# All five engine programs of a spectral token tower in another written-out order

### Which function is being tuned?

```python
h = layer_norm(x @ fc0_w + fc0_b, ln0_g, ln0_b)         # 128 images, 64 x 64, 32 channels
for i in range(4):
    x_ft = jnp.fft.rfft2(x)                             # of h, channels first
    out_ft[:, :, :12, :12] = einsum('bixy,ioxy->boxy', x_ft[:, :, :12, :12], w1)
    out_ft[:, :, -12:, :12] = einsum('bixy,ioxy->boxy', x_ft[:, :, -12:, :12], w2)
    x1 = jnp.fft.irfft2(out_ft, s=(64, 64))
    x2 = einsum('bchw,oc->bohw', h, conv_w[i]) + conv_b[i]
    h = layer_norm(x1 + x2, ln_g[i], ln_b[i])
    if i < 3:
        h = gelu(h)
h = gelu(h @ fc1_w + fc1_b); h = gelu(h @ fc2_w + fc2_b); h = h @ fc3_w + fc3_b
# then a small transformer on the 65 x 64 tokens of each image: window attention,
# a mixture of experts, linear attention, a mixture of experts
```

### What does the change do?

Tables that said at which step a call stands are replaced by a branch for each of the 8 steps, in all five programs, with another order of the calls inside. Iterations after g = FORWARD (16) keep their old order. The two PSUM banks that the mixes write change places, and the wait of the first mix is for one half fewer; a wait for that half stands before the last mix fill. The calls themselves are the same. The core of the diff, TensorE, SyncE and GpSimd (ScalarE and VectorE are cut to the steps where their order differs):

```diff
     def mix_out(f):
-        return inv_ps[f % 2][:, f // 2 * KX * NV * QI:(f // 2 + 1) * KX * NV * QI]
+        return inv_ps[1 - f % 2][:, f // 2 * KX * NV * QI:(f // 2 + 1) * KX * NV * QI]
...
-    MIX_AT = {(0, 0): ((1, 0),), (0, 1): ((1, 1),), (1, 0): ((2, 0),), (1, 1): ((2, 1),)}
-    FIRST_MIX_AT = NCH - 1
-    FORWARD_Y_AT = {(2, 0): 0, (2, 1): 1, (3, 0): 2, (3, 1): 3}
...
@@ SyncE
-                if t in STORE_AT:
-                    of, half = (g, 1) if STORE_AT[t] == 0 else (g + 1, 0)
-                    if 0 <= of < SLOTS:
-                        store_rstd(of, half)
-                if 0 <= NCH * g + t + AHEAD < NCH * SLOTS:
-                    load_scale(NCH * g + t + AHEAD)
...
+                elif t == 1:
+                    if forward:
+                        turn(g - 1, 3)
+                    if weights:
+                        load_weights(layer + 1, 2 * quad + 0)
+                    if 0 <= NCH * g + t + AHEAD < NCH * SLOTS:
+                        load_scale(NCH * g + t + AHEAD)
+                elif t == 2:
+                    if g >= 0:
+                        store_rstd(g, 1)
+                    if weights:
+                        load_weights(layer + 1, 2 * quad + 1)
+                    if 0 <= NCH * g + t + AHEAD < NCH * SLOTS:
+                        load_scale(NCH * g + t + AHEAD)
+                elif t == 3:
+                    if modes:
+                        store_modes(g - 2)
+                    if 0 <= NCH * g + t + AHEAD < NCH * SLOTS:
+                        load_scale(NCH * g + t + AHEAD)
+                    if modes:
+                        load_mixed(g + 2)
+                elif t == 4:
+                    if 0 <= NCH * g + t + AHEAD < NCH * SLOTS:
+                        load_scale(NCH * g + t + AHEAD)
+                    if has_forward(g):
+                        turn(g, 0)
+                    if has_forward(g):
+                        turn(g, 1)
...
+                elif t == 6:
+                    if following:
+                        store_rstd(g + 1, 0)
+                    if has_forward(g):
+                        turn(g, 2)
+                    if 0 <= NCH * g + t + AHEAD < NCH * SLOTS:
+                        load_scale(NCH * g + t + AHEAD)
...
-                if t == 0 and has_forward(g - 1):
-                    turn(g - 1, T_FILLS - 1)
-                if t == MODES_AT and has_forward(g - 2):
-                    store_modes(g - 2)
-                    load_mixed(g + 2)
...
-                if t in TURN_AT and has_forward(g):
-                    turn(g, TURN_AT[t])
...
@@ TensorE
-                    pe.wait_ge(s["inv_half"], D_FILLS * (g + 3 - nq + 1) - 1)
+                    pe.wait_ge(s["inv_half"], D_FILLS * (g + 3 - nq) + 2)
+            if (n, half) == (MIX_FILLS - 1, 0) and has_inverse(g + 3):
+
+                pe.wait_ge(s["inv_half"], D_FILLS * (g + 3 - nq) + 3)
...
-                if following:
-                    convolve(g + 1, t)
-                    conv_modes(g + 1, t)
-                if t > 0 and following:
-                    add_var(g + 1, t - 1)
-                if t == 0 and g >= 0:
-                    add_var(g, NCH - 1)
-                spectral(g, t, 0)
-                spectral(g, t, 1)
...
+                elif t == 0:
+                    if mixed_late:
+                        mix(g - 2, 1, 0)
+                    if following:
+                        convolve(g + 1, t)
+                        conv_modes(g + 1, t)
+                    if g >= 0:
+                        add_var(g, NCH - 1)
+                    if mixed_late:
+                        mix(g - 2, 1, 1)
...
+                elif t == 2:
+                    if mixed_late:
+                        mix(g - 2, 2, 1)
+                    if following:
+                        convolve(g + 1, t)
+                        conv_modes(g + 1, t)
+                    if forward:
+                        forward_y(g - 1, 0)
+                    if forward:
+                        forward_y(g - 1, 1)
+                    if following:
+                        add_var(g + 1, t - 1)
...
+                elif t == 5:
+                    if following:
+                        convolve(g + 1, t)
+                        conv_modes(g + 1, t)
+                    if forward:
+                        vary(g - 1, 0)
+                    if following:
+                        add_var(g + 1, t - 1)
+                    if inverse:
+                        inverse_w(g + 2, 0)
...
+                elif t == 7:
+                    if mixed_now:
+                        mix(g - 1, 0, 0)
+                    if following:
+                        convolve(g + 1, t)
+                        conv_modes(g + 1, t)
+                    if following:
+                        add_var(g + 1, t - 1)
+                    if mixed_now:
+                        mix(g - 1, 0, 1)
...
@@ ScalarE
+                elif t == 5:
+                    if following:
+                        square(g + 1, t)
+                    if g >= 0:
+                        gelu(g, t)
+                    if forward:
+                        take_variants(g - 1, 0)
+                    if inverse:
+                        half_high(g + 2, 0)
+                    if g >= 0:
+                        high_h(g, t)
+                    if forward:
+                        take_variants(g - 1, 1)
+                elif t == 6:
+                    if g >= 0:
+                        gelu(g, t)
+                    if inverse:
+                        half_high(g + 2, 1)
+                    if inverse:
+                        half_high(g + 2, 2)
+                    if following:
+                        square(g + 1, t)
+                    if g >= 0:
+                        high_h(g, t)
...
@@ VectorE
+                elif t == 5:
+                    if following:
+                        deviation(g + 1, t)
+                    if g >= 0:
+                        normalize(g, t)
...
@@ GpSimd
-                if g >= 0:
-                    low_h(g, t)
-                if t % HALF_NCH == 0 and (g, t) != (0, 0):
-                    of, half = (g, 1) if t == 0 else (g + 1, 0)
-                    if 0 <= of < SLOTS:
-                        root_rest(of, half)
...
+                if t == 0:
+                    if g != 0 and 0 <= g < SLOTS:
+                        root_rest(g, 1)
+                    if g >= 0:
+                        low_h(g, t)
...
+                elif t == 4:
+                    if 0 <= g + 1 < SLOTS:
+                        root_rest(g + 1, 0)
+                    if g >= 0:
+                        low_h(g, t)
```

More of the change, by code:

```diff
@@ L339, in load_weights @@
         def load_weights(layer, piece):
+            if layer > 1 and piece == 0:
+                sp.wait_ge(s["mix_done"], MIX_FILLS * nq * (layer - 1))
             n = MODES * CH // WEIGHT_PIECES
@@ new lines, in sp_program @@
+                weights = layer >= 0 and quad < 2 and layer + 1 < LAYERS
+                if t == 0:
[30 more added lines that the diff above has]
+                elif t == 5:
+                    if 0 <= NCH * g + t + AHEAD < NCH * SLOTS:
+                        load_scale(NCH * g + t + AHEAD)
+                elif t == 6:
[3 more added lines that the diff above has]
+                        turn(g, 2)
+                    if 0 <= NCH * g + t + AHEAD < NCH * SLOTS:
+                        load_scale(NCH * g + t + AHEAD)
+                elif t == 7:
+                    if 0 <= NCH * g + t + AHEAD < NCH * SLOTS:
+                        load_scale(NCH * g + t + AHEAD)
@@ L682, in pe_program @@
         pe.wait_ge(s["fc0_ready"], 1)
[L684 to L700, removed]
         for g in range(-1, SLOTS):
@@ L704, in pe_program @@
             for t in range(NCH):
[L705 to L713 removed]
+                forward = has_forward(g - 1)
+                inverse = has_inverse(g + 2)
+                mixed_late = has_forward(g - 2) and not has_last_modes(g - 2)
@@ new lines, in act_program @@
+                if g > FORWARD:
+                    if g < HEAD_FROM:
+                        gelu(g, t)
+                        high_h(g, t)
+                        if following:
+                            square(g + 1, t)
+                    for f in takes(g, t):
+                        half_high(g + 2, f)
+                elif t == 0:
+                    if g >= 0:
+                        gelu(g, t)
+                    if following:
+                        square(g + 1, t)
+                    if g >= 0:
+                        high_h(g, t)
+                elif t == 1:
+                    if following:
+                        square(g + 1, t)
+                    if g >= 0:
+                        gelu(g, t)
+                    if g >= 0:
+                        high_h(g, t)
+                elif t == 2:
+                    if g >= 0:
+                        gelu(g, t)
+                    if g >= 0:
```

(215 more changed lines are left out.)

78 lines of the change are left out of this document (50 added, 28 removed).

### What does the profiler show before the change?

The page is one execution under the profiler, slowest core; times in us unless marked ns, Lnnn a source line. Parts: engine busy times, 40 slices in busy tenths (PEclk is TensorE's granted clock), DMA queues, the critical chain, the costliest instruction groups (busy, mean ns, idle before and its releaser), DMA issues.

```text
span 1088.7 us, 31168 instructions; the slowest of 8 cores (1078.5 to 1088.7 us)
## 1 busy us (share of the span) xinstructions
PE 908.1 (83%) x12993; PEld 593.1 (54%) x12993; DVE 599.3 (55%) x1129; ACT 598.4 (55%) x1058; POOL 524.2 (48%) x762
## 2 busy tenths in 40 slices
PE   6467987998798899789988987989789596996878
PEld 2134665776676677667767774333212154555743
DVE  4746555664656665556656655545311576366356
ACT  2446556665665666566657665747578162641230
POOL 5895367763477844577634353545520251330020
PEclk9856599999988999888989998999889555555588
DMA  4658679768977877886677674444442200000000
GB/s 105 180 127 136 165 164 154 150 132 165 158 173 130 145 165 176 167 154 144 137 137 154 133 141 118 116 116 117 118 118 61 57 2 0 2 1 1 1 0 10
DMA packets 216154, 120.58 MB, mean 111 GB/s; under 512 B 183421, under 2 KB 184749, under 8 KB 216015
## 3 DMA queue, kind: packets, MB, share of 16 engines
q1 hardware_dynamic: 216015, 118.60, 52.1%
HBM read 61.52 MB, written 10.89 MB: 67 GB/s over the span
## 4 chain that ended last, share of the span: by engine, by line
PE 38%; ACT 11%; DVE 11%; SPq 11%; DMA 11%; issue 9%; POOL 8%; ACTq 0%; DVEq 0%; POOLq 0%
PE bank L203 13%; DMA scale<-rstd_dram 5%; SPq L412 4%; PE bank L1411 4%; DVE dev L906 3%; ACT dev L752 3%; POOL hidden L1153 3%; DMA rstd_dram<-rstd 3%; PE bank L642 3%; SPq L351 3%; SPq L388 2%; DMA spec_dram<-stage 2%; PE bank L506 2%; PE bank L604 2%; ACT squares L741 2%
## 5 line engine op out<-in xcount | busy, mean ns | idle before, releaser
L1153 POOL TENSOR_TENSOR hidden<-dev,hidden 128x512 f16<-128x512 f32 x160 | 192.3, 1204 | 218.9 <-ACT hidden L758 217.0
L752 ACT ACTIVATE dev<-dev,shift,gain 128x512 f32<-128x512 f32 x136 | 110.6, 813 | 173.1 <-DVE dev L906 170.3
L906 DVE TENSOR_TENSOR dev<-dev,scale 128x512 f32<-128x512 f32 x160 | 136.5, 853 | 105.4 <-DMA scale<-rstd_dram 104.7
L898 DVE TENSOR_SCALAR dev<-bank,bias 128x512 f32<-128x512 f32 x160 | 119.5, 747 | 106.6 <-PE bank L203 105.9
L741 ACT ACTIVATE squares<-dev 128x512 f32<-128x512 f32 x144 | 89.5, 621 | 53.2 <-DVE dev L898 53.2
L203 PE MATMUL bank<-inv_y,half_inv 104*128 104x256 f16 x768 | 115.6, 291 | 2.9 <-issue 2.9
L203 PEld LDWEIGHTS bank<-inv_y,half_inv 104*128 104x128 f16 x768 | 98.0, 147 | 35.7 <-issue 11.4
L506 PE MATMUL bank<-squares,mean_sel 128*32 128x64 f32 x2560 | 78.7, 248 | 46.2 <-ACT squares L741 42.5
L203 PE MATMUL bank<-hidden,conv_w 128*128 128x512 f16 x384 | 113.8, 408 | 0.8 <-DVE dev L898 0.8
L203 PE MATMUL bank<-fwd_y,rows 128*128 128x52 f16 x1536 | 102.3, 228 | 2.1 <-DMA rows<-hidden 1.7
L604 PE MATMUL bank<-variants,mix_w 128*32 128x16 f32 x4992 | 61.3, 188 | 49.9 <-issue 38.2
(11 more groups left out here) (279 smaller groups left out, 1560.3 us busy)
## 6 DMA issues: line engine op xcount, KB each, us to landing
scale<-rstd_dram SPq DMA_DIRECT2D x160, 256.0 KB, 3.9
mix_w<-in_mix_w SPq DMA_DIRECT2D x16, 624.0 KB, 5.6
mix_w<-hidden SPq DMA_DIRECT2D x132, 64.0 KB, 2.0
rstd_dram<-rstd SPq DMA_DIRECT2D x160, 32.0 KB
spec_dram<-stage SPq DMA_DIRECT2D x32, 156.0 KB, 3.8
mixed<-spec_dram SPq DMA_DIRECT2D x16, 312.0 KB, 3.4
variants<-hidden SPq DMA_DIRECT2D x60, 64.0 KB, 2.0
rows<-hidden SPq DMA_TRANSPOSE x128
```

Of the source, the lines that this page charges most:

```text
L752: act.activation(chunk, chunk, ACT.Gelu if 1 <= P < LAYERS else ACT.Identity, bias=shift[:, P:P + 1], scale=gain[:, P:P + 1]).then_inc(s[" ...
L898: dve.tensor_scalar(dev_chunk(g, t), conv_bank(g, t)[:], 1 / W_SCALE, bias[:, P:P + 1], ALU.mult, ALU.add).then_inc(s["dev_ready"], 1)
L906: dve.tensor_tensor(d, d, scale[n % SCALES][:], ALU.mult).then_inc(s["normed"], 1)
L1153: pool.tensor_tensor(state[:, QCOLS + t * CHUNK:QCOLS + (t + 1) * CHUNK], dev_chunk(g, t), state[:, t * CHUNK:(t + 1) * CHUNK], ALU.subtra ...
```

### How long did it take before?

| | before |
|---|---|
| median of 3 runs | 1090.97 us |
| the profiled execution, its time | 1090.47 us |
| its span, slowest core | 1088.7 us (cores 1078.5 to 1088.7) |
| granted TensorE clock, that core | 0.823 |
| TensorE busy | 908.1 us (83%) |
| VectorE / ScalarE / GpSimd busy | 599.3 / 598.4 / 524.2 us |
| hardware DMA queue | 118.60 MB, 52.1% of 16 engines |
| chain that ended last | PE 38%, ACT 11%, DVE 11%, SPq 11%, DMA 11%, issue 9%, POOL 8% |

### What was predicted before the run?

The prediction took nearly full TensorE as the bound, so only its own idle time could be won or new idle time made. The terms 10 + 5 + 2 - 7 gave 10 us less, thus 1081 us, range 1066 to 1098 us.

### Faster or slower?

Faster: a run takes 2.8% less time than it did.

The changed kernel takes 1061.31 us (median of 4 runs, 1057.89 to 1064.98) against 1091.89 us for the kernel before on the same chip: 30.6 us less, ratio 0.9724 with a 95% interval of 0.9685 to 0.9763. The forecast was 1081 us, 1066 to 1098: the right side, but a third of the size, and outside the range. In some executions the cores of one die show a lower granted clock and take some per cent longer; medians here are over all executions, ratios leave those out.

The account below looks back on a forecast made before the run.

Parts of the forecast that it names:

- TensorE is nearly full, so only its own idle time can be won; the mixes between other work win 10 us, and 5 more from the squares: TensorE, busy 33.0 of 38 us: moved mixes remove most of 11.3 us inverse waits, a third of 16.2 us for squares.
- The root ahead of the low half saves 1 us an iteration, but mostly where TensorE isn't waiting, 0 to 3 us: GpSimd: root ahead of the 1.16 us low half shortens the chain to the scales about 1 us; counted 0 to 3.
- the sum: Forecast's total for the whole kernel: 10 + 5 + 2 - 7 = 10 us less, thus 1081 us.
- only spelled out differently: Much of the rest of the change was held to be the same order written differently; no time counted for it.
- The transposes ahead of the scale load cost 5 to 8 us: Queue, sixth step: 2.78 us of transposes delay each iteration's first scale up to 2.8 us; 5 to 8 us back.
- the last transposes stood behind the same scale load before: Last transposes: stood behind the same scale load before and still do; an example of what is only spelled out differently.

### Why was the prediction right or wrong?

The main cause of the 30.6 us lies on a path that TensorE's list of waits doesn't show, the one by which the scale of a slot's first chunks comes back: VectorE reads the variance of chunks 0 to 3 of the next slot, GpSimd takes the root, SyncE's queue stores it and loads it as scale, and VectorE, which goes by its written order, can't pass chunk 0 without it. SyncE's new order alone gave 12 us (1080.2 us, ratio 0.9889). With the root ahead of the low half on GpSimd as well it was 1071.4 us against 1091.9, 20 of the 30 us, and with the new orders of ScalarE and VectorE and the rest of GpSimd's added 1063.4 us. TensorE's new order gave nothing: 1096.6 against 1093.1 us alone, and 1063.4 instead of 1061.3 when it alone was undone.

That these orders carry the gain is shown by the runs; that they do it through this ring is read from the traces. An iteration went from 37.50 to 35.65 us and VectorE's wait for scales in it from 3.0 to 1.8 us, nearly all at the first two chunks of a slot. The second root of each iteration is not on the ring: for its scale VectorE waited in none of 112 cases before and in 5 after. And the ring is not alone. With SyncE's order and the root moved, VectorE waited only 0.9 us an iteration for scales, and at the first chunk in 66 of 112 cases, but the iteration still took 36.07 us; what paces the rest was not tried.

**"TensorE is nearly full, so only its own idle time can be won; the mixes between other work win 10 us, and 5 more from the squares": wrong, and the step that failed first.** With TensorE's order alone the wait for squares did fall, from 16.2 to 2.9 us. But TensorE reached its next wait earlier: the one for the inverse halves grew from 10.5 to 19.8 us and one for transposed rows of 11.5 us appeared, with 71.4 us idle instead of 72.4, and the kernel gained nothing. A busy share of 33.0 in 38 us had been taken as the proof that TensorE sets the pace (and the 36 us an iteration were those of one, the mean is 37.5). Its idle time did fall, by 17.7 us or 1.2 us an iteration in the changed kernel, but by what other engines' orders brought forward.

**"The root ahead of the low half saves 1 us an iteration, but mostly where TensorE isn't waiting, 0 to 3 us": the mechanism right, its worth wrong.** The mean gap between the start of the root on VectorE and its first operation on GpSimd fell from 1.6 to 0.08 us in both halves. Beside SyncE's order the root's new place was worth 0.9%, 10 us (1080.2 to 1071.4 us, ratios 0.9889 and 0.9797). There the gap of the first half fell by 1.55 us and the iteration by 0.6 us: not all of it comes back, but what does comes back in every iteration.

**What the sum left out: the orders of ScalarE and VectorE.** The forecast had them among what is "only spelled out differently". ScalarE now makes the high half of chunk 4 behind the spectra. With GpSimd's old order that holds up the low half, the root behind it (4.97 us from its start to GpSimd) and the kernel: 1113.6 us by themselves, 1120.7 us with SyncE's order. With the root in front the same orders gain: 1063.4 against 1071.4 us. GpSimd's order decides between 1120.7 and 1063.4 us. It holds the root's place and another spread of the centering of weights, which no run took apart; but the iterations in which nothing is centered shortened as much (3.3 us) as the others (3.1 us), which leaves the root's place. In the step from 1071.4 to 1063.4 us the other spread doesn't show as a gain either: the iterations without centering shortened by 0.8 us, the others became 0.1 us longer. The forecast judged the two calls by the 1.16 us of the low half itself, and not by what the low half waits for.

**"The transposes ahead of the scale load cost 5 to 8 us": right as a term.** That move alone costs 7 us (1099.9 us, ratio 1.0063). But it was taken for the whole of the queue's new order, which alone gains 12 us. With the transposes before it (`turn(g, 1)`) brought forward into step 4 too, it is 1092.6 us (1.0025), and the rest of the queue's order, the mode stores and a scale load ahead of the wait for the mixed modes, turns it into a gain: 1080.2 us. In that rest the queue's wait for the modes fell from 66.9 to 45.3 us, the root's store went out 0.83 us after the root's end instead of 1.86, and VectorE's wait at the first chunk fell from 3.0 to 2.0 us an iteration. Besides the scale load behind the mode stores that rest has only the place of the weights, and the iterations without weights gained as much (0.8 us in the mean) as those with them (0.7 us). That points to the scale load ahead of the wait, which was not run apart.

The Trainium skill, Perfetto Trace Analysis, section DMA Instruction — HWDGE (DVE, Sync), says that on trn2 the DMA engines don't wait on semaphores; its timeline has that wait at the sequencer. The traces agree: the load of the mixed modes held SyncE's queue for 64.2 us in all in the kernel before, and nothing was issued behind it meanwhile.

```profile
SPq L377 <- DMA spec_dram<-stage: 64.2, 15, 7.2
SPq L351 <- POOL rstd L1111: 44.6, 17, 5.7
SPq L362 <- DMA rstd_dram<-rstd: 41.7, 29, 3.9
```
```profile
SPq L338 <- POOL rstd L1327: 54.1, 17, 5.2
SPq L364 <- DMA spec_dram<-stage: 41.2, 14, 5.4
SPq L349 <- DMA rstd_dram<-rstd: 17.2, 15, 1.4
```

These are the queue's waits in the kernel before (125 to 680 us) and in the changed one (125 to 650 us). The two waits for landings fell by 47.5 us together; the one for the root grew by 9.5, as the queue is there before the root is.

**Only spelled out differently, "the last transposes stood behind the same scale load before": right.** Of the 27.1 us saved in 14 and a half iterations, 17.7 us are idle time of TensorE and 9.4 us shorter busy time, the same matmuls at a granted clock of 0.95 instead of 0.92. That is a split and not a second cause: with TensorE's old order in the changed kernel the granted clock was 0.91 as before (0.92) and the busy time 468.2 us, and the kernel took 1063.4 us all the same, with 50.9 us idle. And TensorE's new order alone had 0.94 and gained nothing.

A step of the changed kernel shows both ends of the ring (timeline of its slowest core):

```profile
513.20 0.21 DVE L1035 TENSOR_SCALAR var_eps<-bank 128x64 f32<-128x64 f32 x1
513.45 0.20 DVE L1042 TENSOR_SCALAR rstd<-var_eps 128x64 int32<-128x64 int32 x1
513.72 0.29 POOL L1321 TENSOR_TENSOR newton<-rstd 128x64 f32<-128x64 f32 x1 [5.05 <-DVE rstd L1042]
...
517.77 1.16 POOL L1369 TENSOR_TENSOR hidden<-dev,hidden 128x512 f16<-128x512 f32 x1
...
520.46 2.56 SPq L338 DMA_DIRECT2D rstd_dram<-rstd  x4
...
523.12 2.59 SPq L375 DMA_TRANSPOSE rows<-hidden  x2
...
525.81 2.53 SPq L349 DMA_DIRECT2D scale<-rstd_dram  x3
...
530.08 0.69 DVE L1066 TENSOR_TENSOR dev<-dev,scale 128x512 f32<-128x512 f32 x1 [2.75 <-DMA scale<-rstd_dram]
```

GpSimd begins 0.07 us after VectorE's second operation on the root, and the low half stands behind the root at 517.77. The rest of the way is the queue's: the store goes out 2.65 us after the root's end at 517.81 (1.41 us in the mean), the transposes take their 2.6 us, and the normalize follows 4.27 us behind the first scale load. What is left in this ring is mostly in the queue; whether it can be had was not tried.

### What carries over to other kernels?

When an engine is 87% busy, as TensorE is in these iterations, its list of waits still doesn't say what sets the pace: look for rings of waits and written order that come back to the same engine once an iteration (here variance, root, DRAM, scale), see at which link that engine really waits, and judge every move by whether it lengthens one. A call that stands in front of a link of that ring costs what it waits for, not what it takes, and in a queue that waits in order a load that must wait is best put behind everything that needn't. What is put into such a wait must not be longer than it: 2.8 us of transposes in a wait of 1.4 us cost 7 us. Orders of several engines are to be tried together and apart: one that costs 20 us by itself can be worth 8 us once another is right.

### What did the runs show of the hardware that was not expected?

The second of VectorE's two operations that start the root (an int32 tensor_scalar of 128x64) takes 0.20 us, but up to about ten times that while GpSimd runs the large subtraction that centers the weights. In the changed kernel:

```profile
496.07 2.37 POOL L1360 TENSOR_TENSOR mix_w<-mix_w,w_fold 128x1248 f32<-128x1248 f32 x1
...
496.69 1.81 DVE L1042 TENSOR_SCALAR rstd<-var_eps 128x64 int32<-128x64 int32 x1
```

It ends at 498.50, just after GpSimd's at 498.44. Over the 8 cores of the changed kernel it took 1.59 us in the mean in the 50 cases that overlap such a subtraction, and 0.20 us in the 270 others. The Trainium skill, GPSIMD Engine Reference, section 1. Specifications, says that GpSimd's SBUF interfaces are shared with VectorE, with contention for VectorE instructions in a 2-port mode or with two inputs in SBUF. This one has a single input; that it runs in such a mode no trace here shows, but the times fit.

The same three convolution matmuls took 0.82 us at 499.47 us and 1.46 us at 504.37 us, with nothing between but matmuls without a gap of TensorE. The granted clock fell from 1.00 to 0.52 there, from the level of 2.4 to that of 1.2 GHz for nearly the whole stretch (columns as above, the clock third from the end):

```profile
500.80:504.10 3.30, 3.30 (x58) 3.23 (x60) 1.00 (x2) 3.27 (x8) 2.88 (x7) 1.00 0.00 1
504.10:507.50 3.40, 3.40 (x41) 1.84 (x37) 2.13 (x6) 2.21 (x5) 2.84 (x4) 0.52 0.21 46
```

The Trainium skill, TensorE: Matmul & The Clock Gate, section What's actually happening, ties the gate to how busy the array has recently been. Here the fall came after 4.7 us in which TensorE was busy throughout, and the means don't follow its idle time alone: over 14 and a half iterations the clock was 0.92 with 72.4 us idle, 0.95 with 54.7 us (the changed kernel), but 0.91 with 50.9 us (TensorE's old order in it).
